# Whole-tile value products: block-diagonal transposed probabilities in place of 32x32 blocks

## The chip, the cores and the metric

The kernel runs on one core of one Trainium2 chip. The metric is the device time of one execution in microseconds (us), the median of several runs. The core's engines work at the same time, each with its own instruction stream, and wait for one another by semaphores: TensorE (PE; its weight loads are PEld), VectorE (DVE), ScalarE (ACT), GpSimd (POOL), and SyncE (SP), which issues DMAs.

## The reference

Input x is 8 sequences of 512 tokens with 256 channels. Two layers follow, each of the form x = x + s * silu(g). In layer 0, s is a differential attention along the sequence and g a routed low-rank product. In layer 1, which the change touches, s is an attention over the 8 batch entries of one sequence position (slen = 8, bsz = 512 after the axes' naming), with distance embeddings for keys and values:

```python
qkv = inputs @ W_in.T + b_in            # 16 heads of 64
q, k, v = ...                            # [bsz, h, slen, d]
q = q * d ** (-0.5)
dist = jnp.minimum(jnp.abs(idx[None, :] - idx[:, None]), 10)
attn = einsum('bhsd,bhtd->bhst', q, k) + einsum('bhsd,std->bhst', q, k_dist_emb[dist])
attn = softmax(attn, axis=-1)
out = einsum('bhst,bhtd->bhsd', attn, v) + einsum('bhst,std->bhsd', attn, v_dist_emb[dist])
return out @ W_out.T + b_out             # and g = sqrt((xn@cos(..))^2 + (xn@sin(..))^2)
```

So each token attends to 8 tokens only.

## The kernel before, in words

Layer 0 runs first, layer 1 starts when it is done (about 695 us into the span). Layer 1 works on 8 groups ("i") of 512 tokens (TOK), held as TT = 4 tiles of 128 tokens on the partitions. Heads go in pairs: HP = 8 pairs, k = 0 to 7. Since a token attends to 8 neighbours, scores are computed only in blocks of BLK = 32 tokens by 32 tokens; 4 such blocks lie on the diagonal of a tile, 16 in a group (NBLK), and a mask (`rm`, from `apart`) removes what lies in a block but not among the 8.

TensorE follows the list of `layer1_steps`: V 0 to 7 (values), Q and K for pair 0, then for each pair hp: Q, K of hp + 1, S of hp (scores), AV of hp - 2 (values weighted with probabilities); at the end F 0 (for the gate) in place of Q, K, S 7, AV 5, F 1, F 2, AV 6, F 3, AV 7. Each V, Q, K, F is `three`, six products at L1429 in fp32r. Then come the output projection W (L1552, eight products for each of four tiles), the transposes of the next group's normalised tokens (L1438), the transpose of the summed probabilities PD (L1538), and a last product per tile (L1556). The next group starts with `distances` (L1461).

For each pair the softmax runs over four engines: DVE `scores` adds the mask (L1694, waits for S) and takes the maximum (L1697); POOL subtracts it (L1833); ACT takes the exponential (L1580); DVE `key_sums` sums and inverts (L1705 to L1715); POOL `weigh` multiplies (L1840); DVE `transposed_blocks` transposes in 32x32 blocks (L1724) into `pt`; PE multiplies with v (AV, L1523) into `o_ps`; ACT copies to `ot` with the bias (L1619). DVE's order in a group is: for each k, `key_sums(k-1)`, `scores(k)`, `transposed_blocks(k-1)`; after k = 1 `norm_stats` of the next group (L1643), after k = 3 `normalise` (L1654), from k = 4 parts of `by_distance` (L1737); then `key_sums(7)`, `transposed_blocks(7)`, `low_parts` of the next group (L1660, waits for ACT), the other half of `by_distance` and the reads of the output.

`ex`, `sc`, `pt` and `qt`, `kt` have two buffers each, used by k % 2. The scores' PSUM `s_ps` is one buffer: S of k + 1 waits for `scores(k)`. The 32x32 blocks of one AV go to four PSUM banks, one for each position q of the block in its tile (`o_ps[.., q, ..]`), since each works on other rows of the array. `misc` and `fin`, PSUM banks for other uses, are two of these four. So AV of k waits until ACT has copied AV of k - 1 (`ot_ok`), and the output projection takes its tiles in the order `W_ORDER` = 1, 2, 0, 3, of which tiles 0 and 3 use banks of `o_ps`.

Of the kernel before, what the change touches and what calls it, by code (L numbers as in the profile page):

```python
# [20 lines left out]
ACT = mybir.ActivationFunctionType  # L21
# [40 lines left out]
NBLK = TOK // BLK  # L62
BLOCKS = P // BLK
NEG = -1e30
# [75 lines left out]
class Shared:  # L140
# [3 lines left out]
    def __init__(self, nc, ctx):  # L144
# [35 lines left out]

        self.pt = [low[:, i * TOK // 2:(i + 1) * TOK // 2].rearrange("p (h t k) -> p h t k", h=2, t=TT) for i in range(2)]
        self.xn1, self.xr1, self.xt1 = [low[:, i * KC * 2 * E:(i + 1) * KC * 2 * E] for i in range(2, 5)]
# [1074 lines left out]
W_ORDER = (1, 2, 0, 3)  # L1257

W_DONE = {t: n + 1 for n, t in enumerate(W_ORDER)}


def layer1(nc, io, shared, x1_dram, out):
    with ExitStack() as ctx:
# [44 lines left out]
        s_ps = banks("s_ps", 2)  # L1308
        o_ps = banks("o_ps", BLOCKS)
        misc, fin = o_ps[:, 2, :], o_ps[:, 3, :]  # L1310

        m = Semaphores()
        m.w_low, m.u_load = shared.w_low, shared.u_load
        m.bout_load = sem("bout_load1")
        m.consts_ok = sem("consts_ok1")
        m.g_psum, m.g_ok = shared.g_psum, shared.g_ok
# [101 lines left out]
        def _(pe):  # L1418
# [33 lines left out]
            for kc in range(KC):  # L1452
                transposes(0, kc, (misc, fin)[kc])
            pe.wait_ge(m.w_low, KC)

            def distances(i):
# [9 lines left out]
            def body(i):  # L1466
# [8 lines left out]
                for kind, k in steps:  # L1475
# [36 lines left out]
                    if kind == "AV":  # L1512
                        pe.wait_ge(m.pt_ok, HP * i + k + 1)
                        if k == 0:
                            pe.wait_ge(m.v_ok, 2 * TT * (i + 1))
                            wait(pe, m.so_ok, TT * i)
                        wait(pe, m.ot_ok, HP * i + k)
                        for blk in range(NBLK):
                            q, t = blk % 4, blk // 4
                            rows = slice(BLK * q, BLK * (q + 1))  # L1520
                            for h in range(2):
                                c = D1 * (2 * k + h)
                                mm = pe.matmul(o_ps[D1 * h:D1 * (h + 1), q, BLK * t:BLK * (t + 1)],  # L1523
                                               v[rows, t, c:c + D1], pt[k % 2][rows, h, t, :], start=True, stop=True)
                        mm.then_inc(m.o_psum, 1)
# [4 lines left out]

                for n, t in enumerate(W_ORDER):
                    if 1 <= n <= KC and not last:
                        transposes(i + 1, n - 1)
                    if n == 3:
                        pe.wait_ge(m.pd_ok, 2 * (i + 1))
                        misc_free()
                        for u in range(TT):
                            mm = pe.transpose(misc[:, u * P:(u + 1) * P], pd[:, u, :, :].rearrange("p h r -> p (h r)"),  # L1538
                                              ident[:, :])
                        mm.then_inc(m.pd_psum, 1)  # L1540
                        prev_misc[0] = ("PD", i, 0)
                    if n == 0:
                        if isinstance(i, int) and i == 0:
                            pe.wait_ge(m.g_ok, 3)
                        wait(pe, m.so_ok, TT * i)
                        pe.wait_ge(m.ot_ok, HP * i + HP - 1)
                    if t in (1, 2):
                        free_pr(i, "W", t)
                    for hp in range(HP):
                        if n == 0 and hp == HP - 1:  # L1550
                            pe.wait_ge(m.ot_ok, HP * (i + 1))
                        pe.matmul(w_bank(t)[:, 0:E], ot[:, hp, t * P:(t + 1) * P], wout[:, hp, :],  # L1552
                                  start=(hp == 0), stop=False)
# [9 lines left out]
        def _(act):  # L1563
# [13 lines left out]
            def exp_pair(i, k):  # L1577
                act.wait_ge(m.sub_ok, HP * i + k + 1)
                wait(act, m.pt_ok, HP * i + k - 1)
                act.activation(ex[:, k % 2, :, :, :], sc[:, k % 2, :, :, :], ACT.Exp, scale=D1 ** -0.5).then_inc(m.ex_ok, 1)  # L1580

            def body(i):
                last = isinstance(i, int) and i >= NT1 - 1
                for kind, k in steps:
# [29 lines left out]
                    if kind == "AV":  # L1614
                        act.wait_ge(m.o_psum, HP * i + k + 1)
                        if k == 0:
                            wait(act, m.w_psum, TT * i)

                        act.activation(ot[:, k, :].rearrange("p (t q n) -> p t q n", t=TT, q=BLOCKS),  # L1619
                                       o_ps[:, :, 0:TT * BLK].rearrange("p q (t n) -> p t q n", t=TT), ACT.Identity,  # L1620
                                       bias=bqkv[:, 2 * HP + k:2 * HP + k + 1]).then_inc(m.ot_ok, 1)
# [16 lines left out]
        def _(dve):  # L1638
# [79 lines left out]
            def transposed_blocks(i, k):  # L1718
# [4 lines left out]
                wait(dve, m.o_psum, n - 1)  # L1723
                dve.transpose(pt[k % 2].rearrange("p h t k -> p (h t k)"),  # L1724
                              e.rearrange("p h t k -> p (h t k)")).then_inc(m.pt_ok, 1)

# [91 lines left out]
        @block.gpsimd  # L1818
        def _(pool):
            pool.wait_ge(m.consts_ok, 1)  # L1820
            pool.wait_ge(m.x_load, 16)
# [132 lines left out]
```

## Time and profile before

| | |
|---|---|
| runs | 1301.92, 1296.42, 1296.77 us; median 1296.77 |
| profiled execution | 1301.92 us, span of the trace 1300.0 us |
| PE busy | 1204.6 us, 93% |
| DVE busy | 866.6 us, 67% |
| ACT busy | 672.8 us, 52% |
| POOL busy | 592.9 us, 46% |
| mean granted TensorE clock | 0.962 of full speed |

The profile is of one execution. Busy times overlap between engines. The span is the time from the first to the last instruction in the trace.

### The profile page before, as it was taken

How to read it: one execution, taken by the hardware profiler on the slowest of the kernel's cores; microseconds unless marked ns; L12 is line 12 of the kernel's file. 1: busy time of each engine (PE TensorE's matmuls, PEld its weight loads, DVE VectorE, ACT ScalarE, POOL GpSimd, SP SyncE). 2: the span in 40 equal slices, each digit the busy share in tenths (PEclk: the TensorE clock that was granted, in tenths of full speed). 3: DMA queues.
4: the chain of work that ended last, by engine and by line, in shares of the span. 5: the costliest groups of instructions: out<-in, count | busy, mean ns of one | idle time of the engine just before them, and what ended most of it. 6: DMA issues, size and time to landing. Idle time of an engine off the chain costs nothing. (4 is left out here: it accounts for less than half of the span.)

```text
span 1300.0 us, 33870 instructions
## 1 busy us (share of the span) xinstructions
PE 1204.6 (93%) x13840; PEld 751.4 (58%) x13840; DVE 866.6 (67%) x1896; ACT 672.8 (52%) x1297; POOL 592.9 (46%) x611
## 2 busy tenths in 40 slices
PE   5888999999999999999975999999999999999997
PEld 4423444343433434434334878787878788787876
DVE  5766676777776777666644666668575766667665
ACT  2455667565565665656662444444444453444453
POOL 2065577675676676667743322313131423323131
PEclk9588999999999999999996999999999999999999
DMA  7634445344354434345222001010100101010100
GB/s 194 134 79 99 102 82 129 88 111 111 78 119 98 110 87 102 90 92 114 112 63 87 3 3 50 4 50 4 50 4 10 43 3 50 4 50 4 33 4 18
DMA packets 57994, 86.74 MB, mean 67 GB/s; under 512 B 8304, under 2 KB 38256, under 8 KB 57840
## 3 DMA queue, kind: packets, MB, share of 16 engines
q1 hardware_dynamic: 57840, 84.58, 26.9%
q8 instruction: 110, 1.80, 0.6%
q14 instruction: 44, 0.36, 0.1%
HBM read 50.40 MB, written 33.55 MB: 65 GB/s over the span
## 5 line engine op out<-in xcount | busy, mean ns | idle before, releaser
L1140 POOL TENSOR_TENSOR room<-room 128x512 f32<-128x512 f32 x248 | 309.0, 1278 | 172.4 <-ACT room L817 172.4
L976 DVE TENSOR_REDUCE negmax<-s_bank 128x1 f32<-128x512 f32 x512 | 330.3, 679 | 66.5 <-PE s_bank L670 66.5
L817 ACT ACTIVATE room<-t_bank 128x512 f32<-128x512 f32 x512 | 282.4, 593 | 111.3 <-PE t_bank L680 107.6
L680 PE MATMUL t_bank<-qst,kst 50*128 50x512 f32 x512 | 210.3, 474 | 25.3 <-ACT room L817 22.9
L670 PE MATMUL s_bank<-kst,qst 48*128 48x512 f32 x512 | 216.6, 490 | 6.1 <-DVE negmax L976 3.7
L680 PEld LDWEIGHTS t_bank<-qst,kst 50*128 50x128 f32 x512 | 84.0, 189 | 148.7 <-ACT room L817 93.1
L1853 POOL TENSOR_TENSOR win<-rt,apart 128x512 f32<-128x512 f32 x32 | 41.9, 1331 | 232.0 <-DVE rt L1683 232.0
L693 PE MATMUL a_bank<-room,v 128*32 128x512 f32 x1024 | 142.0, 628 | 0.7
L1840 POOL TENSOR_TENSOR ex<-ex,rc 128x256 f32<-128x256 f32 x64 | 41.8, 654 | 142.7 <-DVE rc L1711 142.7
L1429 PE MATMUL pr<-xt_h,win_h 128*128 128x512 f32 x256 | 106.2, 415 | 0.8 <-issue 0.8
L1429 PE MATMUL pr<-xt_h,win_l 128*128 128x512 f32 x256 | 100.9, 394 | 0.0
L1429 PE MATMUL pr<-xt_l,win_h 128*128 128x512 f32 x256 | 100.4, 392 | 0.0
L670 PEld LDWEIGHTS s_bank<-kst,qst 48*128 48x128 f32 x512 | 87.0, 194 | 18.6 <-DVE negmax L976 14.9
L1595 ACT ACTIVATE win<-pr 128x512 f32<-128x512 f32 x64 | 38.3, 599 | 94.3 <-PE pr L1429 94.3
L1603 ACT ACTIVATE qt<-pr,bqkv 128x512 f32<-128x512 f32 x64 | 44.1, 689 | 66.9 <-PE pr L1429 66.9
L1737 DVE SCALAR_TENSOR_TENSOR p<-pc,own,p 128x256 f32<-128x256 f32 x128 | 70.0, 547 | 3.1
L1683 DVE SCALAR_TENSOR_TENSOR rt<-r,own,rt 128x256 f32<-128x256 f32 x112 | 69.0, 616 | 4.0
L1619 ACT ACTIVATE room<-o_ps,bqkv 128x512 f32<-128x512 f32 x64 | 44.1, 690 | 46.5 <-PE o_ps L1523 46.5
L1705 DVE TENSOR_REDUCE ec<-ex 128x64 f32<-128x256 f32 x64 | 39.2, 613 | 41.7 <-ACT ex L1580 41.7
L717 PE MATMUL d_bank<-room,pick 128*32 128x512 f32 x496 | 66.4, 607 | 0.0
L987 DVE TENSOR_TENSOR qk_l<-misc,qk_h 128x512 fp32r<-128x512 f32 x30 | 20.7, 691 | 60.7 <-ACT qk_h L829 60.7
L1603 ACT ACTIVATE room<-pr,bqkv 128x512 f32<-128x512 f32 x64 | 44.0, 687 | 29.7 <-PE pr L1429 29.7
(247 smaller groups left out, 2296.8 us busy)
## 6 DMA issues: line engine op xcount, KB each, us to landing
park<-qk_h SPq DMA_DIRECT2D x128, 128.0 KB, 2.4
qst<-park SPq DMA_DIRECT2D x64, 192.0 KB, 3.8
kst<-park SPq DMA_DIRECT2D x64, 192.0 KB, 4.4
park<-qk_l SPq DMA_DIRECT2D x64, 128.0 KB, 2.4
room<-in_x SPq DMA_DIRECT2D x8, 512.0 KB, 3.8
xr<-in_x SPq DMA_DIRECT2D x8, 512.0 KB, 4.7
room<-x SPq DMA_DIRECT2D x8, 512.0 KB, 3.9
out<-so SPq DMA_DIRECT2D x32, 128.0 KB, 1.7
```

What stands on the lines that cost most here:

```text
L670: pe.matmul(s_bank[S_BANK[w]][:, :], qst[slot][rows, j, c * P:(c + 1) * P], kst[slot][rows, j, :], start=True, stop=True).then_inc(m.s_don ...
L680: pe.matmul(t_bank[w % 2][:, :], kst[slot][rows, j, c * P:(c + 1) * P], qst[slot][rows, j, :], start=True, stop=True).then_inc(m.t_done, 1)
L693: mm = pe.matmul(a_bank[BLK * h:BLK * h + BLK, :], v[:, c, hg * P + h * DH0:hg * P + (h + 1) * DH0], probs[:, c, h, :], start=(c == 0), st ...
L717: mm = pe.matmul(d_bank[BLK * h:BLK * h + BLK, :], pick[:, hf, :], sums[:, pair, h, :], start=first, stop=last)
L817: act.activation(probs[:, c, j, :], t_bank[w % 2][:, :], ACT.Exp, scale=SCALE0).then_inc(m.exp_done, 1)
L976: dve.tensor_reduce(negmax[:, i_par, 2 * odd + j, c:c + 1], s_bank[S_BANK[w]][:, :], X, ALU.max, negate=True).then_inc(m.max_done, 1)
L1140: add = pool.tensor_tensor(sums[:, pair, h, :], probs[:, 2 * pair, h, :], probs[:, 2 * pair + 1, h, :], ALU.add)
L1429: mm = pe.matmul(dst, a(kc), b(kc), start=(n == 0), stop=(n == 3 * KC - 1))
L1603: act.activation((qt, kt)[side][:, k % 2, :], bank, ACT.Identity, bias=bqkv[:, HP * side + k:HP * side + k + 1]).then_inc(m.qk_ok, 1)
L1619: act.activation(ot[:, k, :].rearrange("p (t q n) -> p t q n", t=TT, q=BLOCKS), o_ps[:, :, 0:TT * BLK].rearrange("p q (t n) -> p t q n", t ...
L1683: dve.scalar_tensor_tensor(dst, src, own[:, s:s + 1], dst, op0=ALU.mult, op1=ALU.add).then_inc(m.r_sum, 1)
L1737: dve.scalar_tensor_tensor(dst, pc[:, heads, :, :], own[:, s:s + 1], dst, op0=ALU.mult, op1=ALU.add).then_inc(m.p15_sum, 1)
```

## The change

The probabilities of a pair are transposed into a block-diagonal 128x128 matrix for each tile and head instead of into a compact 128x32 one. `pt` grows from 256 to 1024 elements in a partition for each of its two buffers; what lies off the diagonal blocks is zeroed once, by POOL, at the start of the layer. The one 128-partition transpose becomes four, one for each group of 32 partitions, whose output lies at the group's own columns. AV then needs one product for each tile and head, with 128 rows of v and 128 columns of `pt`, in one PSUM bank for a pair; `o_ps` becomes two banks used by k % 2, and `misc` and `fin` become banks of their own. AV of k now waits for the copy of AV of k - 2. `W_ORDER` is unchanged for the last products and for the reads, but the main output products go in the order 0, 1, 2, 3, with the transposes of the next group's tokens ahead of tiles 0 and 1 and PD ahead of tile 3.

```diff
-BLOCKS = P // BLK
...
-        self.pt = [low[:, i * TOK // 2:(i + 1) * TOK // 2].rearrange("p (h t k) -> p h t k", h=2, t=TT) for i in range(2)]
+        self.pt = [low[:, i * KC * 2 * E:(i + 1) * KC * 2 * E].rearrange("p (h t k) -> p h t k", h=2, t=TT) for i in range(2)]
...
-        o_ps = banks("o_ps", BLOCKS)
-        misc, fin = o_ps[:, 2, :], o_ps[:, 3, :]
+        o_ps = banks("o_ps", 2)
+        misc = banks("misc1")[:, 0, :]
+        fin = banks("fin")[:, 0, :]
...
             pe.wait_ge(m.w_low, KC)
+            pe.wait_ge(m.zero_pt, 2)
...
-                        pe.wait_ge(m.pt_ok, HP * i + k + 1)
+                        pe.wait_ge(m.pt_ok, 4 * (HP * i + k + 1))
...
-                        wait(pe, m.ot_ok, HP * i + k)
-                        for blk in range(NBLK):
-                            q, t = blk % 4, blk // 4
-                            rows = slice(BLK * q, BLK * (q + 1))
+                        wait(pe, m.ot_ok, HP * i + k - 1)
+                        for t in range(TT):
                             for h in range(2):
                                 c = D1 * (2 * k + h)
-                                mm = pe.matmul(o_ps[D1 * h:D1 * (h + 1), q, BLK * t:BLK * (t + 1)],
-                                               v[rows, t, c:c + D1], pt[k % 2][rows, h, t, :], start=True, stop=True)
+                                mm = pe.matmul(o_ps[D1 * h:D1 * (h + 1), k % 2, P * t:P * (t + 1)],
+                                               v[:, t, c:c + D1], pt[k % 2][:, h, t, :], start=True, stop=True)
...
-                for n, t in enumerate(W_ORDER):
-                    if 1 <= n <= KC and not last:
-                        transposes(i + 1, n - 1)
-                    if n == 3:
+                for t in range(TT):
+                    if t < KC and not last:
+                        transposes(i + 1, t)
+                    if t == 3:
...
-                wait(act, m.pt_ok, HP * i + k - 1)
+                wait(act, m.pt_ok, 4 * (HP * i + k - 1))
...
-                        act.activation(ot[:, k, :].rearrange("p (t q n) -> p t q n", t=TT, q=BLOCKS),
-                                       o_ps[:, :, 0:TT * BLK].rearrange("p q (t n) -> p t q n", t=TT), ACT.Identity,
+                        act.activation(ot[:, k, :], o_ps[:, k % 2, :], ACT.Identity,
...
-                dve.transpose(pt[k % 2].rearrange("p h t k -> p (h t k)"),
-                              e.rearrange("p h t k -> p (h t k)")).then_inc(m.pt_ok, 1)
+                for q in range(4):
+                    rows = slice(BLK * q, BLK * (q + 1))
+                    dve.transpose(pt[k % 2][rows, :, :, :].rearrange("p h t k -> p (h t) k")[:, :, rows],
+                                  e[rows, :, :, :].rearrange("p h t k -> p (h t) k")).then_inc(m.pt_ok, 1)
...
+            for i in range(2):
+                pool.memset(pt[i][:, :, :, :], 0.0).then_inc(m.zero_pt, 1)
+                pool.wait_ge(m.zero_pt, i + 1)
             pool.wait_ge(m.consts_ok, 1)
```

## Rows read from the trace of the kernel before

**Rows 1.** The page, part 4: the chain that ended last, share of the span by line.
```profile
PE pr L1429 24%; PE pr L1552 4%; PE o_ps L1552 4%; PE o_ps L1523 4%; PE s_ps L1507 3%; PE o_ps L1461 1%; PE o_ps L1438 1%; PE pr L1556 1%; PE o_ps L1556 0%; PE o_ps L1538 0%; PE o_ps L1483 0%; DVE ec L1705 0%; POOL sc L1833 0%; POOL rstd L1829 0%; DVE mx L1697 0%
```

**Rows 2.** Timeline of PE, fifth group of layer 1: start us, us, engine, line, out<-in, count.
```profile
1002.34 1.95 PE L1461 MATMUL o_ps<-gk,room 128*128 128x128 f32 x16
1004.04 0.48 PE L1429 MATMUL pr<-win_h,xt_h 128*128 128x512 f32 x1
...
1028.31 0.76 PE L1507 MATMUL s_ps<-room,qt 64*32 64x32 f32 x64
...
1056.50 0.86 PE L1523 MATMUL o_ps<-room,win 32*64 32x32 f32 x64
1057.29 3.72 PE L1552 MATMUL pr<-room 128*128 128x256 f32 x16
...
1074.51 1.95 PE L1461 MATMUL o_ps<-gk,room 128*128 128x128 f32 x16
```

**Rows 3.** Timeline of DVE, same group; in brackets idle time before, and its releaser.
```profile
1021.81 0.42 DVE L1694 TENSOR_TENSOR sc<-s_ps,win 128x256 f32<-128x256 f32 x1 [3.40 <-PE s_ps L1507]
1022.27 0.42 DVE L1697 TENSOR_REDUCE mx<-sc 128x8 f32<-128x256 f32 x1
...
1026.85 1.36 DVE L1643 BATCH_NORM_STATS2 stat<-xb 128x6 f32<-128x256 f32 x4
...
1032.53 0.62 DVE L1705 TENSOR_REDUCE ec<-ex 128x64 f32<-128x256 f32 x1 [1.38 <-ACT ex L1580]
...
1034.80 0.43 DVE L1724 STREAM_TRANSPOSE room<-ex 128x256 f32<-128x256 f32 x1
1035.16 1.54 DVE L1654 TENSOR_SCALAR room<-xb,mv,rstd 128x256 f32<-128x256 f32 x4
1036.97 0.62 DVE L1705 TENSOR_REDUCE ec<-ex 128x64 f32<-128x256 f32 x1 [0.28 <-ACT ex L1580]
...
1041.41 0.62 DVE L1705 TENSOR_REDUCE ec<-ex 128x64 f32<-128x256 f32 x1 [0.27 <-ACT ex L1580]
...
1045.85 0.62 DVE L1705 TENSOR_REDUCE ec<-ex 128x64 f32<-128x256 f32 x1 [0.26 <-ACT ex L1580]
...
1049.18 0.61 DVE L1705 TENSOR_REDUCE ec<-ex 128x64 f32<-128x256 f32 x1 [0.20 <-ACT ex L1580]
...
1052.56 0.62 DVE L1705 TENSOR_REDUCE ec<-ex 128x64 f32<-128x256 f32 x1 [0.20 <-ACT ex L1580]
...
1054.43 0.45 DVE L1724 STREAM_TRANSPOSE room<-ex 128x256 f32<-128x256 f32 x1 [0.51 <-POOL ex L1840]
...
1063.21 4.12 DVE L1737 SCALAR_TENSOR_TENSOR p<-pc,own,p 128x256 f32<-128x256 f32 x8
```

**Rows 4.** Timelines of PE in layer 0 and of PE weight loads (PEld) in layer 1.
```profile
509.43 1.06 PE L693 MATMUL a_bank<-room,v 128*32 128x512 f32 x8
...
1002.12 1.97 PEld L1461 LDWEIGHTS o_ps<-gk,room 128*128 128x128 f32 x16
```

**Rows 5.** Groups of instructions by form, DVE, whole span: busy us, mean ns.
```profile
L1715 DVE TENSOR_TENSOR pc<-ec,rc 128x64 f32<-128x64 f32 x64 | 14.4, 225 | 2.2
...
L991 DVE TENSOR_TENSOR ml<-misc,mh 16x128 fp32r<-16x128 f32 x31 | 8.6, 277 | 11.8 <-ACT mh L839 11.8
```

**Rows 6.** Timeline of PE, first and last group of layer 1.
```profile
737.26 0.76 PE L1507 MATMUL s_ps<-room,qt 64*32 64x32 f32 x64
...
767.20 0.86 PE L1523 MATMUL o_ps<-room,win 32*64 32x32 f32 x64
...
1247.43 0.76 PE L1507 MATMUL s_ps<-room,qt 64*32 64x32 f32 x64
...
1275.65 0.85 PE L1523 MATMUL o_ps<-room,win 32*64 32x32 f32 x64
```

**Rows 7.** Timeline of POOL, start of layer 1.
```profile
697.85 0.91 POOL L1827 TENSOR_SCALAR veps<-mv 128x4 f32<-128x4 f32 x1 [3.10 <-DVE mv L1648]
...
726.20 0.89 POOL L1860 MEMSET p<- 128x960 f32 x1
```

More of the change, by code:

```diff
@@ L1314, in layer1 @@
         m.bout_load = sem("bout_load1")
+        m.zero_pt = sem("zero_pt1")
         m.consts_ok = sem("consts_ok1")
@@ L1541, in body @@
                         prev_misc[0] = ("PD", i, 0)
-                    if n == 0:
+                    if t == 0:
                         if isinstance(i, int) and i == 0:
@@ L1549, in body @@
                     for hp in range(HP):
-                        if n == 0 and hp == HP - 1:
+                        if t == 0 and hp == HP - 1:
                             pe.wait_ge(m.ot_ok, HP * (i + 1))
```

## Prediction

> **What bounds the kernel now.** I read the chain that ended last, then the timeline of one group of layer 1 engine by engine, then the waits. The chain [rows 1] is made of TensorE lines of layer 1: the projections (L1429), the output projection (L1552), the value products (L1523) and the scores (L1507); Vector and GpSimd lines appear with 0%. Layer 1 has eight groups of 512 tokens. From one group's first distance product to the next is 1074.51 - 1002.34 = 72.17 us [rows 2], and TensorE works back to back in it. So extra TensorE time there costs its full length, and the other engines cost nothing until TensorE waits for them.
>
> How near they are is in the Vector rows [rows 3]. Each head pair k asks Vector for scores(k), a maximum, the transpose of pair k-1, in places other work, then key_sums(k). The idle time in brackets ahead of key_sums is all that Vector has spare: 1.38 us at k = 2, 0.28 at k = 3 (0.27 and 0.26 at k = 4 and 5), 0.20 at k = 6 and again at k = 7. From k = 3 on Vector is nearly full. The last transpose starts at 1054.43 and takes 0.45, so pt(7) is there at 1054.88; TensorE starts AV(7) at 1056.50 [rows 2]. The slack is 1.62 us.
>
> **The value product on TensorE.** Before, 64 small instructions: AV(7) starts at 1056.50 and the next line at 1057.29, so 0.79 us. After, 8 products, two instructions each (as 32 products gave 64 records before), each 128 rows by 64 columns with 128 moving elements. The fp32 form with 128 moving elements (L1461) starts 16 instructions from 1002.34 to 1004.04, when the next line starts [rows 2]: 1.70/16 = 0.106 us each. One at a time, 16 take 1.7 us. But the two heads write different column halves, and layer 0 has such a case: eight instructions with 512 elements on four column groups end in 1.06 us [rows 4]; at four times 0.106 each they would need 3.4 us one after the other. Two halves at once make 0.85, with a little for the start 0.9 us, which I take: +0.1 for each of 64 blocks. Bounds: +0 (as long as now) and +1.0. Could the weight loads spoil the overlap? The load row shows 16 loads of 128 columns in 1.97 us [rows 4] beside those 16 products in 1.95 [rows 2], all on full rows, so loads hide. The Trainium skill ("TensorE: Matmul & The Clock Gate", Part 3) says that a weight load overlaps a running matmul only when the row group differs; by it the new form, which always uses all rows, would expose its loads. The trace disagrees for full-row fp32 products, with the 1.97 us just read.
>
> **The transposes on Vector.** One transpose of 128x256 becomes four on 32 partitions with the same 256 elements in each. A Vector instruction's length goes by the elements in a partition, not by the partitions: the 16x128 form takes 277 ns [rows 5], between the 225 of 128x64 [rows 5] and the 0.42 us of 128x256 [rows 3]. So each stays near 0.43 us. What counts is the step from one to the next. The free-running step is 1035.16 - 1034.80 = 0.36; the step to an instruction that waits for its predecessor is 1022.27 - 1021.81 = 0.46 for a 0.42 one, hence up to 0.47 here [rows 3]. The short step is seen only between instructions on the same 128 partitions; each of the new four works on other partitions than the one ahead, and no row overlaps such a pair. I take end to start: 0.44. A pair then costs 4 x 0.44 - 0.36 = 1.40 us more (bounds 1.08 with 0.36, 1.52 with 0.47).
> The Trainium skill ("VectorE: DVE Perf Modes", Two Vector instructions with no wait between them) speaks against this change: an instruction whose input or output starts in another group of 32 partitions than the last one's starts only when every earlier one has finished. With that rule the time is the forecast's, without it the first rival's; no row of before can show it.
>
> **Where the delay goes.** Call D(k) the delay of key_sums(k) in that group; each step adds 1.40 and takes off the idle time there [rows 3]. D(1) = 1.40 (no idle there, norm_stats lies ahead of it), D(2) = 1.42, D(3) = 2.54, D(4) = 3.67, D(5) = 4.81, D(6) = 6.01, D(7) = 7.21. The exponential that key_sums waits for stays ahead of it, since it depends on the maximum of the same pair, which is late by one step less. The last wait, 0.51 us for GpSimd's weigh(7) [rows 3], moves with key_sums(7). So the last transposes start at 1054.43 + 7.21 = 1061.64, and end 1.76 later, at 1063.40. AV(7) starts there instead of 1056.50: +6.9 us. TensorE begins to wait earlier, at AV(4), then at S(7), which waits for Vector's scores(6), at AV(5) and AV(6), all inside the 6.9. The double buffered o_ps frees AV(k) from the copy of AV(k-1); without it AV(7) would also wait for a late copy.
> Behind AV(7) I expect nothing more. The transposes of the next group's tokens now stand ahead of the first output products instead of after the first; four output products of 3.72 us each [rows 2] follow, and Vector's eight by_distance steps, 4.12 us together [rows 3], fit beside them as before. The new order costs and saves nothing while TensorE is full. The next group starts clean: Vector and GpSimd wait for S(0).
>
> **The sum.** From S(2) to AV(7) the eight groups take 29.94 us in the first, 28.22 in the last [rows 6], together 230.5. After, 1063.40 - 1028.31 = 35.09 in each of seven; what some groups have there now over the last one's 28.22 (up to 1.7 us, in which TensorE waits for nothing that the profile shows) vanishes under it. The last group has no norm_stats and normalise, 1.36 + 1.54 = 2.9 us less for Vector [rows 3]: 32.2. Sum 277.8, +47.3 us. AV(7) itself +0.1 in each: +0.8; the earlier +0.1 lie under the stall. The zeroing of pt: two memsets of 1024 elements at 0.89 for 960 [rows 7], 1.9 us, in the 3.10 us in which GpSimd waits at the layer's start [rows 7]; it can begin only with the layer, so I add 0.3 (1.9 if that cover were gone). Total +48.4. The profiled execution has 1301.92 us (span 1300.0 and 1.9 around it) and lies 5.15 above the median of 1296.77. 1301.9 + 48.4 = 1350.3, against the median 1345.
>
> **Rivals.**
> 1. The transposes flow at 0.36 us. D(7) = 4.97, last transposes 1059.40 to 1060.91, S(2) to AV(7) 32.6 us (29.7 in the last group): 257.9 - 230.5 = 27.4, with 1.1 of small terms +28.5: 1325 us. For it: every free pair of rows. Against it: the change of partitions. 20%.
> 2. TensorE runs the two heads one after the other: +0.9 more for each AV. Six of eight lie under Vector's delay; AV(7) doesn't, nor part of the earlier ones in the last group: +7 to +10 us, 1352 to 1355. Against it: the four column groups [rows 4]. Together with the longest step on Vector (0.47: D(7) = 8.05, +0.9 us in each group) it reaches 1360. 12%.
> 3. The weight loads are exposed: each of 16 instructions waits for a load of 0.12 (1.97/16 [rows 4]) and then runs 0.11, 3.7 us in a block, 2.9 more than now. TensorE then sets the pace, 64 x 2.9 = +186 us: 1483. Against it: the load row itself. 1%. The load rule of the Trainium skill, cited above, would give this one.
> 4. Not slower: a 32-partition transpose costs a fraction. The delay is nothing if eight times the added time stays under 1.62 + 2.59 (the idle of [rows 3] summed) = 4.2 us, so 0.53 for a pair, 0.22 us for one transpose. Then TensorE decides: 64 x 0.1 = +6.4, +0.3 at the start, less 230.5 - 8 x 28.22 = 4.7 us if fewer instructions cure the stalls: 1299, no change that can be told. For it: a quarter of the partitions. 5%, of which 2 for more than 0.5% faster, if AV also ran shorter than now.
>
> **Chances and range.** Forecast 62%, 1345 us; rivals 20, 12, 1 and 5%. From the free step with slightly more absorbed (1318) to one-at-a-time products with the longest step (1360), a little on top for a transpose slowed by its strided output: 1317 to 1366. A measurement here tells about 0.5% from no change. Slower by more than that: 94%, same 4%, faster 2%.
>
> **What the profile would show.** AV blocks with 16 records in about 0.9 us; four transposes of 32 partitions for each pair, 0.43 us long and 0.44 apart (0.36: rival 1); Vector's idle ahead of key_sums gone from k = 3 on; TensorE waiting for Vector's transposes at AV(4) to AV(7); a group of 79 us instead of 72. Wrong: a transpose of 0.2 us; a granted clock that falls in the pauses, which would lengthen the rest.

## The result and the profile after

The change made the kernel slower: 1334.63 us median (1329.73 to 1339.92) against 1296.6 us (1291.82 to 1301.92) for the kernel before on the same chip, a ratio of 1.029 with a 95% interval of 1.023 to 1.035: +38 us. The profiled execution took 1343.76 us (span 1341.8) against 1301.92 before: +41.8. Layer 1 alone, from its first distance product to the end, took 1341.8 - 711.1 = 630.7 us against 1300.0 - 710.7 = 589.3: +41.4. Everything that was lost was lost in layer 1. Both profiled executions are the slowest of their kernel, with nearly the same mean granted TensorE clock (0.963 after, 0.962 before), and in both the clock stays at its full 2.4 GHz in layer 1 until the last 4 us. So the waits of TensorE did not bring its clock down, and the clock has no part in the loss. Layer 1 begins anywhere from 698 to 711 us in the executions below, so small differences are better read within layer 1.

Page of the profile after, parts 4 and 5: the chain by engine and by line, then two groups with busy us, mean ns and the idle time ahead of them.

```profile
PE 25%; DVE 17%; issue 5%; POOL 1%; ACT 0%; DMA 0%; DVEq 0%; POOLq 0%; ACTq 0%; SPq 0%
PE pr L1429 12%; DVE room L1724 7%; PE pr L1551 4%; DVE ec L1703 2%; PE fin L1551 2%; PE o_ps L1551 2%; DVE sc L1692 2%; DVE p L1737 2%; PE misc L1462 1%; DVE sm L1706 1%; PE o_ps L1522 1%; DVE rc L1709 1%; DVE room L1652 1%; DVE stat L1641 1%; PE misc L1438 1%
...
L1724 DVE STREAM_TRANSPOSE room<-ex 32x256 f32<-32x256 f32 x256 | 111.0, 433 | 10.1 <-POOL ex L1843 4.1
...
L1522 PE MATMUL o_ps<-room,win 128*64 128x128 f32 x1024 | 70.0, 279 | 30.7 <-DVE room L1724 30.6
```

The chain now runs through Vector for 17% of the span, where it had 1%; its transposes are the second line (7%), and TensorE's projections fall from 24% [rows 1] to 12%. The transposes are 256 of 433 ns, each as long as the 64 whole ones were. TensorE sat idle for 30.7 us ahead of its value products, and Vector's transposes ended 30.6 us of it.

Timeline of PE after, fifth group (start us, us, engine, line, out<-in, count, idle time and what ended it), to set beside [rows 2]:

```profile
1050.48 0.76 PE L1508 MATMUL s_ps<-room,qt 64*32 64x32 f32 x64
...
1056.36 1.09 PE L1522 MATMUL o_ps<-room,win 128*64 128x128 f32 x16 [0.41 <-DVE room L1724]
...
1070.90 1.09 PE L1522 MATMUL o_ps<-room,win 128*64 128x128 f32 x16 [0.46 <-DVE room L1724]
...
1074.15 1.00 PE L1508 MATMUL s_ps<-room,qt 64*32 64x32 f32 x64 [0.55 <-issue]
1076.31 1.09 PE L1522 MATMUL o_ps<-room,win 128*64 128x128 f32 x16 [1.15 <-DVE room L1724]
...
1080.62 1.09 PE L1522 MATMUL o_ps<-room,win 128*64 128x128 f32 x16 [0.23 <-DVE room L1724]
...
1084.76 1.09 PE L1522 MATMUL o_ps<-room,win 128*64 128x128 f32 x16 [1.45 <-DVE room L1724]
1085.78 0.66 PE L1438 MATMUL misc<-ident,room 128*128 128x128 f32 x4
1086.28 3.62 PE L1551 MATMUL fin<-room 128*128 128x256 f32 x16
...
1102.70 1.95 PE L1462 MATMUL misc<-gk,room 128*128 128x128 f32 x16
```

S(2) starts at 1050.48 and AV(7) at 1084.76: 34.28 us, against 1056.50 - 1028.31 = 28.19 before [rows 2]. TensorE waits for Vector at AV(1), AV(4), AV(5), AV(6) and AV(7), the last time for 1.45 us. From AV(7) to the next group 17.94 us pass (18.01 before). An AV block takes 1085.78 - 1084.76 = 1.02 us, 0.79 before.

Timeline of DVE after, same group, to set beside [rows 3]:

```profile
1048.66 1.83 DVE L1724 STREAM_TRANSPOSE room<-ex 32x256 f32<-32x256 f32 x4
1050.52 1.41 DVE L1641 BATCH_NORM_STATS2 stat<-xb 128x6 f32<-128x256 f32 x4
...
1063.61 1.83 DVE L1724 STREAM_TRANSPOSE room<-ex 32x256 f32<-32x256 f32 x4
1065.47 1.53 DVE L1737 SCALAR_TENSOR_TENSOR p<-pc,own,p 128x256 f32<-128x256 f32 x3
1066.91 0.66 DVE L1703 TENSOR_REDUCE ec<-ex 128x64 f32<-128x256 f32 x1
...
1073.63 0.42 DVE L1692 TENSOR_TENSOR sc<-s_ps,win 128x256 f32<-128x256 f32 x1
...
1074.42 1.83 DVE L1724 STREAM_TRANSPOSE room<-ex 32x256 f32<-32x256 f32 x4
1076.28 0.49 DVE L1737 SCALAR_TENSOR_TENSOR p<-pc,own,p 128x256 f32<-128x256 f32 x1
1076.68 0.60 DVE L1703 TENSOR_REDUCE ec<-ex 128x64 f32<-128x256 f32 x1
...
1082.86 1.84 DVE L1724 STREAM_TRANSPOSE room<-ex 32x256 f32<-32x256 f32 x4 [0.51 <-POOL ex L1843]
1087.60 0.69 DVE L1658 TENSOR_TENSOR xt_l<-misc,xt_h 128x512 fp32r<-128x512 f32 x1 [2.90 <-ACT xt_h L1571]
```

Four transposes take 1.83 us, and the next instruction starts 1.86 us after the first, so the step is 0.465 us. The idle time ahead of key_sums (L1703) is gone from k = 1 on: nothing stands in brackets there. scores(6) (L1692) ends at 1074.05, and S(7) above starts at 1074.15. Before the last transposes the 0.51 us for GpSimd's weigh(7) remain. They end at 1084.70, and AV(7) starts at 1084.76. Behind them Vector is idle again, 2.90 us.

In the first seven groups S(2) to AV(7) takes 34.24 to 34.45 us, and 32.24 in the last, which has no tokens of a next group to normalise. The sum is 272.6 against 230.5: +42.1, the whole of the loss in layer 1.

### The profile page after: what moved, and what is told of

Read it like the earlier page. It is cut to its first block and busy times, and to the rows that moved or that the text cites. A ratio compares the mean times of both kernels' runs of the same rounds, so it can differ in the third digit from the quotient of the medians.

```text
span 1341.8 us, 27919 instructions
## 1 busy us (share of the span) xinstructions
PE 1219.0 (91%) x10768; PEld 757.9 (56%) x10768; DVE 942.0 (70%) x2088; ACT 671.7 (50%) x1297; POOL 594.7 (44%) x613
## 5 line engine op out<-in xcount | busy, mean ns | idle before, releaser
L1724 DVE STREAM_TRANSPOSE room<-ex 32x256 f32<-32x256 f32 x256 | 111.0, 433 | 10.1 <-POOL ex L1843 4.1
L1522 PE MATMUL o_ps<-room,win 128*64 128x128 f32 x1024 | 70.0, 279 | 30.7 <-DVE room L1724 30.6
L1522 PEld LDWEIGHTS o_ps<-room,win 128*64 128x64 f32 x1024 | 54.8, 136 | 41.2 <-DVE room L1724 39.9
L1737 DVE SCALAR_TENSOR_TENSOR p<-pc,own,p 128x256 f32<-128x256 f32 x128 | 62.7, 490 | 4.2
```

The source lines that it names most:

```text
L1522: mm = pe.matmul(o_ps[D1 * h:D1 * (h + 1), k % 2, P * t:P * (t + 1)], v[:, t, c:c + D1], pt[k % 2][:, h, t, :], start=True, stop=True)
L1724: dve.transpose(pt[k % 2][rows, :, :, :].rearrange("p h t k -> p (h t) k")[:, :, rows], e[rows, :, :, :].rearrange("p h t k -> p (h t) k") ...
L1737: dve.scalar_tensor_tensor(dst, pc[:, heads, :, :], own[:, s:s + 1], dst, op0=ALU.mult, op1=ALU.add).then_inc(m.p15_sum, 1)
```

## The experiments

Times are medians; "before" is the kernel before on the same chip in the same session. For layer 1 the time runs from its first distance product to the end of the profiled execution. Each of the last two columns is from one execution. They carry the stalls of that execution: e5, e8 and e9, whose value products are those of before, have 227.4 to 228.7 us in the last column, where before has 230.5.

| kernel | us | before, us | ratio (95%) | layer 1, us | S(2) to AV(7), 8 groups |
|---|---|---|---|---|---|
| before | 1296.6 | | | 589.3 | 230.5 |
| after | 1334.6 | 1296.6 | 1.029 (1.023 to 1.035) | 630.7 | 272.6 |
| e1_split_only | 1342.3 | 1290.7 | 1.038 (1.032 to 1.044) | 631.7 | 271.4 |
| e2_same_partitions | 1314.7 | 1290.7 | 1.018 (1.014 to 1.021) | 606.8 | 243.2 |
| e3_one_transpose | 1301.1 | 1290.7 | 1.007 (1.004 to 1.009) | 592.5 | 234.5 |
| e4_distance_late | 1312.9 | 1290.7 | 1.017 (1.012 to 1.022) | 606.1 | 244.4 |
| e5_small_subtract | 1292.5 (one) | 1293.8 | | 585.9 | 227.4 |
| e6_single_buffer | 1336.7 (one) | 1293.8 | | 632.3 | 274.1 |
| e7_old_order | 1333.2 (one) | 1293.8 | | 633.4 | 272.7 |
| e8_two_of_64 | 1295.2 | 1293.8 | 1.002 (1.000 to 1.004) | 587.5 | 228.7 |
| e9_early_tokens | 1292.3 | 1292.2 | 1.000 (0.998 to 1.002) | 583.5 | 227.5 |

### e1: the split alone

```diff
-                dve.transpose(pt[k % 2].rearrange("p h t k -> p (h t k)"), ...).then_inc(m.pt_ok, 1)
+                for q in range(4):
+                    rows = slice(BLK * q, BLK * (q + 1))
+                    tr = dve.transpose(pt[k % 2][rows, :, :, :].rearrange("p h t k -> p (h t k)"),
+                                       e[rows, :, :, :].rearrange("p h t k -> p (h t k)"))
+                tr.then_inc(m.pt_ok, 1)
```

> Kernel before, with its transpose alone split into four on 32 partitions each, into the same compact places; TensorE's small products stay. Theory (the time is lost on Vector: a transpose on other partitions than the one ahead starts only when that one has ended, step 0.46 us): four in 1.8 us, AV blocks of 0.79 us, TensorE waits for the transposes from AV(4) or so on, 34 us from S(2) to AV(7) instead of 28.2, in all +36 us, 1333. Rival (the wider products on TensorE are the cost): 1297, no change.

Timelines of DVE (one pair, then the last of the fifth group) and PE (its AV(7)) of this kernel:

```profile
1052.93 1.77 DVE L1726 STREAM_TRANSPOSE room<-ex 32x256 f32<-32x256 f32 x4
1054.73 0.60 DVE L1705 TENSOR_REDUCE ec<-ex 128x64 f32<-128x256 f32 x1
...
1081.02 1.78 DVE L1726 STREAM_TRANSPOSE room<-ex 32x256 f32<-32x256 f32 x4 [0.51 <-POOL ex L1843]
...
1083.09 0.85 PE L1523 MATMUL o_ps<-room,win 32*64 32x32 f32 x64 [0.85 <-ACT room L1619]
```

The split alone costs as much as the whole change: +42.4 us in layer 1 against +41.4, with TensorE's small products untouched. S(2) to AV(7) takes 34.1 us in the fifth group, as expected, and the step is (1.77 - 0.43)/3 = 0.45 us. The last row shows one thing more: the last transposes end at 1081.02 + 1.78 = 1082.80, and AV(7) starts at 1083.09, after 0.85 us of waiting that ScalarE's copy ended. ScalarE runs its instructions in order, and ahead of the copy of AV(6) it waited 3.16 us for GpSimd (L1875), whose work stands behind the late weigh(7). With one buffer for o_ps, late copies add to late transposes.

The median missed: +51.6 us over its own before, where +36 was expected and after has +38; its interval (1.032 to 1.044) overlaps that of after only just. Part of it is TensorE's clock, which the expectation had left out. The mean granted clock of the four runs is 0.957 to 0.961, against 0.963 to 0.972 in the runs of before. In layer 1 of the profiled execution the granted clock falls seven times to half (1.2 GHz), for 3.41 us each; an eighth fall lies at the very end, as in every run. Each fall comes within 2 us of a wait of TensorE ahead of a value product. Six of the seven lie between S(2) and AV(7), where Vector sets the time; the one behind AV(7) of the third group shows, with 19.6 us to the next group instead of 18.0. So of the +42.4 us 40.9 lie between S(2) and AV(7), and 1.6 are the clock's. Where the rest of the median's excess lies isn't shown.

### e2: as many transposes, all on the same 32 partitions

```diff
                 dve.transpose(pt[k % 2].rearrange("p h t k -> p (h t k)"), ...)
+                for q in range(3):
+                    tr = dve.transpose(shared.spare[0:BLK, k % 2, q, :],
+                                       e[0:BLK, :, :, :].rearrange("p h t k -> p (h t k)"))
+                tr.then_inc(m.pt_ok, 1)
```

> Kernel before, with three more transposes of 32 partitions behind each whole one, all reading and writing partitions 0 to 31 (into unused places; their results are not used). Same count of Vector instructions as in the split, but no change of partitions. Theory (the change of partitions makes each wait for the end of the one ahead): here the step is 0.36 us, 1.08 us more for a pair, 8 x 1.08 - 2.59 - 1.62 = 4.4 us in a group, +28 us at the most, 1320 to 1325, and the four take 1.5 us in all. Rival (four instructions cost the same wherever they lie, each its full length): step 0.46, time as the split, 1333.

Timeline of DVE, fifth group:

```profile
1035.34 0.43 DVE L1725 STREAM_TRANSPOSE room<-ex 128x256 f32<-128x256 f32 x1
1035.70 1.04 DVE L1728 STREAM_TRANSPOSE room<-ex 32x256 f32<-32x256 f32 x3
1036.67 0.55 DVE L1706 TENSOR_REDUCE ec<-ex 128x64 f32<-128x256 f32 x1
```

Timeline of PE, AV(7) of the same group and the first output product behind it, then a stretch of 3.41 us (busy time of PE, PEld, DVE, ACT and POOL, then the granted TensorE clock, 0.50, and the DMA's share and rate):

```profile
1062.24 0.97 PE L1524 MATMUL o_ps<-room,win 32*64 32x32 f32 x64 [1.71 <-ACT room L1620]
1063.14 5.24 PE L1553 MATMUL pr<-room 128*128 128x256 f32 x16
...
1062.83:1066.24 3.41, 3.41 (x35) 2.76 (x23) 0.00 (x0) 0.69 (x1) 0.56 (x1) 0.50 0.02 5
```

Three in 1.04 us at 0.39 each: the step is (1.04 - 0.39)/2 = 0.33 us, and the next instruction starts 1.33 us after the first transpose, against 1.86 us after. Same engine, same operation, same count, same size: what differs is whether each works on other partitions than the one ahead. The loss falls from +42.4 (e1) to +17.6 us in layer 1, the ratio from 1.038 to 1.018. The theory holds, and the rival, that four instructions cost the same wherever they lie, is out. Of the +17.6 us only 243.2 - 230.5 = 12.7 lie between S(2) and AV(7), where e1 has 40.9. The other 4.9 are TensorE's clock: behind AV(7) it falls three times to half (1.2 GHz) for 3.41 us, each time 0.6 to 1.9 us behind the start of an AV(7) that had waited 1.6 to 1.7 us, and each fall costs 1.6 to 1.7 us. The second row shows one: 16 output instructions take 5.24 us instead of 3.72. Part of the 12.7 is again the single buffer: in the fifth group the transposes end at 1061.58, and AV(7) starts at 1062.24, when ScalarE's copy is done.

### e3: TensorE's side of the change alone

```diff
-                for q in range(4):
-                    rows = slice(BLK * q, BLK * (q + 1))
-                    dve.transpose(pt[k % 2][rows, :, :, :].rearrange("p h t k -> p (h t) k")[:, :, rows], ...)
+                dve.transpose(pt[k % 2].rearrange("p h t k -> p (h t) k")[:, :, 0:BLK],
+                              e.rearrange("p h t k -> p (h t) k")).then_inc(m.pt_ok, 4)
```

> Kernel after, with one transpose of 128 partitions that writes the first 32 columns of each 128 in place of the four; it leaves out three quarters of the block-diagonal placing, so the output is another. TensorE's wide products, the banks and the order stay. Theory (Vector's three more transposes are the loss): TensorE sets the pace again, AV blocks of 1.02 us against 0.79, 64 x 0.23 = +14.7 us less up to 4.7 us of stalls, 1307 to 1311; the strided output doesn't lengthen the transpose (0.43 us). Rival (TensorE's side is the cost): near 1335.

Timeline of PE, fifth group:

```profile
1022.44 0.76 PE L1508 MATMUL s_ps<-room,qt 64*32 64x32 f32 x64
...
1051.77 1.09 PE L1522 MATMUL o_ps<-room,win 128*64 128x128 f32 x16
```

Most of the loss is gone: 1.007 (1.004 to 1.009), +3.2 us in layer 1. TensorE sets the pace: S(2) to AV(7) is 29.33 us there and 29.28 to 29.35 in every group, and from 830 us to the end the profile shows no wait of a TensorE product. The ratio gives +8 us and the medians differ by 10.5, at or a little below the lower end of the expected +10 to +14. The wide products cost what was expected, 64 x 0.23 = 14.7 us. But the stalls in which TensorE waited for nothing that the profile shows are all gone, and they were larger than the 4.7 us I had allowed: a group without them would be 29.3 - 7 x 0.23 = 27.7 us (the fifth group of e5, with the small products, has 27.68), so before had 230.5 - 8 x 27.7 = 8.9. In e5, e8 and e9 the same sum gives 6 to 7. The new order gives another 0.3 in each of seven groups (e7), 2.1 us, and the stretch ahead of S(2) is shorter by 0.5 us in all. 14.7 - 8.9 - 2.1 - 0.5 = 3.2, as measured in layer 1. The transpose's strided output doesn't lengthen it.

### e4: Vector's work moved behind the last transposes

```diff
-                    if k >= 4:
-                        by_distance(i, 0, ((0, 1, 2), (3, 4, 5), (6,), (7,))[k - 4])
...
                 transposed_blocks(i, HP - 1)
+                by_distance(i, 0, range(NREL))
```

> Kernel after, with the first eight by_distance steps moved from between the pairs to behind the last transposes, where Vector has 2.9 us idle. Theory (Vector's work ahead of the last transposes sets the time): 8 x 0.49 = 3.9 us less ahead of AV(7) in each group, so 30 us less, 1305 to 1310, with TensorE nearly setting the pace (29.8 us from S(2) to AV(7)) and perhaps a short new wait for PD, whose input comes later. Rival (TensorE sets the pace with its wider products): no change, 1335.

Waits of PE from 830 to 1300 us (total us, times, longest), then its timeline in the fifth group:

```profile
PE o_ps L1522 <- DVE room L1724: 7.2, 12, 0.8
PE misc L1438 <- DVE xt_l L1658: 2.1, 6, 0.3
...
1029.73 0.76 PE L1508 MATMUL s_ps<-room,qt 64*32 64x32 f32 x64
...
1060.33 1.09 PE L1522 MATMUL o_ps<-room,win 128*64 128x128 f32 x16 [0.74 <-DVE room L1724]
```

S(2) to AV(7) falls from 34.28 to 60.33 - 29.73 = 30.60 us, 3.7 us. From start to start the eight steps had taken 3.7 us on Vector too (1.44 us for the three at 1065.47, 0.40 for the one at 1076.28, and the same for the other four): what Vector does ahead of the last transposes passes one to one into the time. Over the eight groups that is 272.6 - 244.4 = 28.2 us. Of it 3.8 come back: a new wait, the second transpose of tokens (L1438) behind low_parts, makes the way from AV(7) to the next group 18.48 us instead of 17.94. Layer 1 took 24.6 us less than after. The ratio went from 1.029 to 1.017, so the medians fell by less than the 30 us expected, and Vector, not TensorE, still sets the pace (7.2 us of waits), where I had expected the two nearly level.

### e5: why an instruction behind the transposes became shorter

In the run after, each by_distance step that follows the transposes directly took 0.49 us, before 0.70. Timeline rows of DVE and POOL of the kernel before:

```profile
1047.92 0.43 DVE L1724 STREAM_TRANSPOSE room<-ex 128x256 f32<-128x256 f32 x1
1048.28 0.70 DVE L1737 SCALAR_TENSOR_TENSOR p<-pc,own,p 128x256 f32<-128x256 f32 x1
...
1048.08 0.62 POOL L1833 TENSOR_TENSOR sc<-sc,mx 128x256 f32<-128x256 f32 x1 [0.39 <-DVE mx L1697]
```

```diff
-                pool.tensor_tensor(sc[:, k % 2, :, :, :], sc[:, k % 2, :, :, :], mx[...].to_broadcast([P, 2, TT, BLK]), ALU.subtract)
+                pool.tensor_tensor(sc[:, k % 2, 0, 0, 0:1], sc[:, k % 2, 0, 0, 0:1], mx[:, k % 2, 0, 0:1], ALU.subtract)
```

> Kernel before, with GpSimd's subtraction of the maximum done for one element instead of 128x256 (left out for the others, so the output is another). Question: why the by_distance instruction behind a transpose took 0.70 us before and 0.49 after. Theory (it ran beside GpSimd's subtraction, 1048.08 to 1048.70, and behind four transposes it no longer does): here it takes 0.49 us behind one transpose too. Rival (it is lengthened by following a transpose so closely): 0.70 stays. The time stays near that of before in both, since TensorE sets it.

The same two instructions in this kernel:

```profile
1040.42 0.43 DVE L1724 STREAM_TRANSPOSE room<-ex 128x256 f32<-128x256 f32 x1
1040.78 0.44 DVE L1737 SCALAR_TENSOR_TENSOR p<-pc,own,p 128x256 f32<-128x256 f32 x1
...
1040.58 0.19 POOL L1833 TENSOR_TENSOR sc<-sc,mx 128x1 f32<-128x1 f32 x1 [0.40 <-DVE mx L1697]
```

With the subtraction cut to one element, the step behind a single transpose takes 0.44 us. So it had been held by GpSimd's subtraction, and not by the transpose. Before, it ended at 1048.98, 0.28 us after the subtraction (1048.70). That agrees with the Trainium skill ("SBUF — State Buffer", Who interferes with whom): a Vector instruction with two SBUF inputs and a GpSimd instruction that reads SBUF exclude each other, and the later one blocks.

### e6: o_ps with one buffer again

```diff
-                        wait(pe, m.ot_ok, HP * i + k - 1)
+                        wait(pe, m.ot_ok, HP * i + k)
```

> Kernel after, with AV(k) waiting for the copy of AV(k-1) again, as if o_ps had one buffer. Theory (the second buffer matters only because Vector's delay made ScalarE's copies late): AV(7) waits for the copy of AV(6), which ended at 1084.78 in the run after when AV(7) began at 1084.76, so at most 0.2 us a group there; within 2 us of after, 34.3 to 34.6 us from S(2) to AV(7). Rival (the second buffer is worth much): over 35 us.

Waits of PE from 830 to 1300 us:

```profile
PE o_ps L1522 <- DVE room L1724: 14.6, 22, 1.4
PE o_ps L1522 <- ACT room L1618: 9.8, 6, 1.6
```

ScalarE's copies now end 9.8 us of TensorE's waits, but these stand in place of waits for Vector: S(2) to AV(7) is 34.43 to 34.63 us in the groups with a successor, 0.2 more than after, as expected. Layer 1 took 632.3 against 630.7 us. One execution; the difference is within what single executions differ.

### e7: the old order of the output products

```diff
-                for t in range(TT):
-                    if t < KC and not last:
-                        transposes(i + 1, t)
-                    if t == 3:
+                for n, t in enumerate(W_ORDER):
+                    if 1 <= n <= KC and not last:
+                        transposes(i + 1, n - 1)
+                    if n == 3:
...
```

> Kernel after, with the output products in the order 1, 2, 0, 3 and the transposes of the next tokens behind the first of them again. Theory (the order is worth nothing while TensorE is full): from AV(7) to the next group 17.94 us within 0.3, as in the run after, no change of time. Rival (transposing earlier saves something): 18.2 us or more, since before had 18.01 with an AV block 0.23 us shorter.

Timeline of PE, fifth group:

```profile
1073.11 1.09 PE L1522 MATMUL o_ps<-room,win 128*64 128x128 f32 x16 [1.45 <-DVE room L1724]
...
1082.02 3.62 PE L1551 MATMUL fin<-room 128*128 128x256 f32 x16
1085.70 0.63 PE L1537 MATMUL misc<-ident,pd 128*128 128x128 f32 x4
...
1091.35 1.95 PE L1462 MATMUL misc<-gk,room 128*128 128x128 f32 x16
```

From AV(7) to the next group 1091.35 - 1073.11 = 18.24 us, 0.3 more than after. The place is the third output product, 3.68 us to PD (L1537) here, where such a product is 3.45 us from the next: PD waits 0.23 us for the bank misc, which Vector's second low_parts frees. The theory was wrong by little, the rival right: the earlier transposes save 0.3 us a group.

### e8: two transposes of 64 partitions

```diff
+                for q in range(2):
+                    rows = slice(2 * BLK * q, 2 * BLK * (q + 1))
+                    tr = dve.transpose(pt[k % 2][rows, :, :, :]..., e[rows, :, :, :]...)
```

> Kernel before, with its transpose split into two on 64 partitions each. Tells where Vector's delay begins to cost. With a step of 0.46 the two take 0.93 us; against 0.57 for the one (0.36 and the 0.21 that its follower gains) that is 0.36 us more for a pair. Theory (nothing is lost up to 8 times the added time = 2.59 + 1.62 = 4.2 us, 0.53 us a pair): 2.9 us of delay in a group, under the 4.2 us of cover, so no change within 0.3%, pt(7) about 1.3 us ahead of AV(7). Rival (any lengthening of Vector's chain shows): a third of the split's loss, +13 us, 1%.

The last transposes (DVE) and AV(7) (PE) of the fifth group:

```profile
1046.97 0.89 DVE L1726 STREAM_TRANSPOSE room<-ex 64x256 f32<-64x256 f32 x2 [0.51 <-PE o_ps L1523]
...
1049.05 0.85 PE L1523 MATMUL o_ps<-room,win 32*64 32x32 f32 x64 [0.49 <-ACT room L1619]
```

No change: 1.002 (1.000 to 1.004). Two take 0.88 to 0.89 us. pt(7) is there at 1047.86, 1.19 us before AV(7) starts (1.3 expected), and the 0.49 us that AV(7) waits are for ScalarE's copy. So 2.9 us of delay cost nothing and left 1.19 us of slack, 4.1 together: the cover of 4.2 us a group that was counted is real.

### e9: the one gain of the change, put into the kernel before

```diff
-                    if 1 <= n <= KC and not last:
-                        transposes(i + 1, n - 1)
+                    if n == 0 and not last:
+                        pe.wait_ge(m.sc_ok, HP * (i + 1))
+                        for kc in range(KC):
+                            transposes(i + 1, kc, s_ps[:, kc, :])
...
```

> Kernel before with the one part of the change that gained: both transposes of the next group's tokens stand ahead of the output products, through the two banks of the scores, which are free by then; all else as before. Theory (they kept PD waiting 0.2 to 0.3 us a group): from AV(7) to the next group 17.7 us instead of 18.01, 7 x 0.3 = 2 us, a ratio of 0.998. Rival (nothing to gain, TensorE is full): 18.01 us, ratio 1.000.

Timeline of PE, AV(7) and the next group:

```profile
1051.48 0.85 PE L1523 MATMUL o_ps<-room,win 32*64 32x32 f32 x64 [0.16 <-ACT room L1621]
...
1069.17 1.95 PE L1461 MATMUL o_ps<-gk,room 128*128 128x128 f32 x16
```

1069.17 - 1051.48 = 17.69 us instead of 18.01, as the theory had it, but the ratio is 1.000 (0.998 to 1.002): 2 us can't be told in the whole.

## The prediction, point by point: what held and which steps missed

**What bounds.** Held: TensorE in layer 1, and Vector with 4.2 us of cover in a group. e8 stays under the cover and costs nothing, e1 goes beyond it and costs as much as the whole change.

**The step between transposes.** Taken as 0.44, end to start, from bounds of 0.36 and 0.47; measured 0.465 in the change, 0.45 in e1. e2 shows the other end, 0.33, and with it that the partitions decide. On this choice 20 us of the forecast hung. The median, 1334.6, lies midway between the forecast (1345) and rival 1 (1325), so the time alone would not have told them apart; the step in the trace does. The rule of the Trainium skill cited there ("VectorE: DVE Perf Modes", Two Vector instructions with no wait between them) agrees: an instruction that starts in another group of 32 partitions had to wait for the end of the one ahead, and three in the same group had not.

**What a pair costs.** This is the term that was mis-sized. The forecast had 1.40 us a pair less the idle time in brackets, so key_sums(7) 7.21 us later; measured against S(2) it came (1081.00 - 1050.48) - (1052.56 - 1028.31) = 6.27 us later, and pt(7) 34.22 us after S(2) where 35.09 was forecast. The four transposes themselves cost more than forecast: 1.86 us to the next instruction instead of 1.76, so 1.50 us a pair, 0.7 us more in seven pairs. Three things outweighed that:

- What follows a transpose became shorter. One by_distance step behind it took 0.70 us before and 0.49 after, three took 1.74 and 1.53: 0.21 us less in each of four pairs. Before, the step started 0.36 us after the transpose and was then held by GpSimd (e5); behind four transposes it no longer was. `normalise` took 1.54 us before and 1.39 after; the cause of that wasn't tested. Together 1.0 us.
- The idle time in brackets counts from the end of the instruction ahead. An instruction that waits for nothing starts 0.09 us before that end: key_sums at 1076.68, behind a step that ends at 1076.28 + 0.49 = 1076.77. So each of the six brackets understated Vector's spare time by 0.08 to 0.09 us, 0.5 us in all.
- A gap of 0.2 us in the key sums of k = 2 was gone.

So a pair with a by_distance step cost 1.86 - 0.36 - 0.21 - 0.09 = 1.20 us more, and 7 pairs 8.9 us in place of 9.8. The idle time of 2.59 us goes off both, as forecast.

**The place of the waits.** As forecast from AV(4) to AV(7). At S(7) the profile names no releaser (0.55 us, "issue"), but scores(6), which S(7) waits for, ends at 1073.63 + 0.42 = 1074.05 and S(7) starts at 1074.15, so by the times it is that wait. Not foreseen: AV(1) waits 0.41 us, because norm_stats lies ahead of key_sums(1). It costs nothing of its own, since AV(7) decides.

**TensorE's products.** Forecast 0.9 us for a block, measured 1.02: two column halves at once bring 1.70 down to 1.02, not to 0.9. The overlap is as forecast, and the term that was too small is "a little for the start". The fifth group's AV(7) took 1.09 us for 16 instructions. The same row up to 1085.50 us, without the last two:

```profile
1084.76 0.98 PE L1522 MATMUL o_ps<-room,win 128*64 128x128 f32 x14 [1.45 <-DVE room L1724]
```

Two instructions more, one for each half, take 0.11 us more, the time of one instruction of the full-width form (0.106): inside the block the halves run side by side. Eight such pairs make 0.87, and the other 0.15 lie at the block's start and end. Loads were hidden, as the row of before had said: 16 products of 128 rows and their 16 loads in 1.09 us. Rival 3 is out, and with it, for this form, the load rule of the Trainium skill ("TensorE: Matmul & The Clock Gate", Part 3) that was weighed there: the measurement decides. As only AV(7) counts, this term was +0.23 for +0.1, 1 us in all.

**Behind AV(7).** "Costs and saves nothing" missed 0.3 us a group (e7).

**The zeroing.** Forecast +0.3 us, under cover. Timeline of POOL after, start of layer 1:

```profile
695.99 1.96 POOL L1821 MEMSET room<- 128x1024 f32 x2 [0.81 <-POOLq L330]
698.31 0.88 POOL L1830 TENSOR_SCALAR veps<-mv 128x4 f32<-128x4 f32 x1 [0.35 <-DVE mv L1646]
```

The two memsets take 1.96 us, and veps starts 0.35 us after them, still waiting for Vector, so the cover held. The first distance product came at 711.09 instead of 710.72.

**The sum.** Forecast +48.4 us on the profiled execution, measured +41.8; against medians 1345 forecast, 1334.6 measured. Of the 6.6 us between, 0.75 us too much in each of seven groups make 5.2 and the order makes 2; AV(7), forecast too short, takes 1 back. That the forecast of the waits came within 0.9 us of 35.09 is luck in part, since the longer step and the shorter followers went opposite ways. The rest of the distance to the median comes from the profiled executions: that of before lies 5 us above its median, that of after 9 us. The last group was forecast at 32.2 us and took 32.24. The double buffer of o_ps did what was said of it: without it the same delay of Vector makes TensorE wait for copies (e1, e2, e6), in the fifth group 0.2 us in e6, 0.3 in e1 and 0.7 in e2.

**The clock.** The forecast named a granted clock that falls in the pauses as a sign of being wrong. In the change it didn't fall, in e1 and e2 it did, after waits of much the same length. What makes the difference wasn't tested.

What stays open: what TensorE's stalls without a shown cause are (8.9 us in layer 1 before), and why they vanish. They are gone in e3, and also in e6 and e7, so neither the second buffer nor the new order is the reason. Whether it is the number of instructions, their shape or the banks wasn't separated.

## What to carry to other kernels

Before an engine off the critical path is given more instructions, add up its idle time up to the last thing that the critical engine waits for, stage by stage: work within that sum is free (e8), work beyond it costs one to one (e4), and work moved behind the deadline comes back as gain. Splitting a Vector transpose by partitions multiplies its cost, since each piece was as long as the whole and waited for the end of the one ahead. Fewer, larger matmuls gained nothing here (1.02 us for 0.79), as the small ones already ran side by side on the array. And when an experiment makes TensorE wait, look at its granted clock before reading the loss: in e2 4.9 of 17.6 us were the clock's.

## What the runs showed of the hardware

- A transpose of 256 elements in a partition takes 0.43 us on 32, 64 or 128 partitions, and 0.39 where it follows another one on the same 32 (e2).
- The step from one Vector transpose to the next is 0.33 us on the same 32 partitions (e2), 0.45 to 0.465 on other ones (e1, after).
- fp32 products of 128 rows by 64 columns with 128 moving elements, alternating between the two column halves, take 0.11 us for two, one in each half, where the 128x128 form takes 0.106 for one; a block of 16 takes 1.02 us with its start and end. The small 32x64 ones took 0.79 us for 64.
- With value blocks of 64 loads and 64 products TensorE showed stalls of up to 1.2 us now and then, marked "issue", that no semaphore explains; with 16 + 16 wide ones they were gone (e3).
- TensorE's granted clock fell to half (1.2 GHz) for 3.41 us at a time in e1 (seven times in layer 1) and e2 (four times), each within 2 us of a wait of 0.4 to 1.9 us ahead of a value product. In after and e6 waits of up to 1.5 and 1.6 us at the same places brought no fall.
- GpSimd's subtraction held a Vector instruction with two SBUF inputs for 0.21 us (e5). The held instruction shows in the timeline with its early start and a longer duration, not with idle time.
